# Third graph layer by pairs of tiles: ScalarE copies 127 fresh columns, VectorE joins the first

**Trace summary.** One profiled execution on the slowest core, in us unless ns is written; L12 is line 12 of the kernel. 1 busy time (PEld: TensorE's weight loads), 2 busy tenths in 40 slices (PEclk: granted clock), 3 DMA queues, 4 the chain that ended last, 5 costly groups with the idle time before them and its releaser, 6 DMA issues. The chain is left out here.

```text
span 4051.1 us, 53630 instructions
## 1 busy us (share of the span) xinstructions
PE 2312.5 (57%) x14300; PEld 1913.8 (47%) x14300; DVE 2779.6 (69%) x7051; ACT 740.4 (18%) x1954; POOL 2188.3 (54%) x2150
## 2 busy tenths in 40 slices
PE   5710666620036208444665555656555888888877
PEld 4510666510025205334565545655544666666654
DVE  3965888994859644877464564444545888888887
ACT  2100100000000001004464310000012333333331
POOL 0876777786067550255777557777432444444441
PEclk7555555855567655657787777677877999999998
DMA  3001332201023110253444243333235555555541
GB/s 121 6 7 34 100 99 84 64 14 40 9 60 61 23 57 7 83 172 74 105 107 105 75 157 104 105 105 104 71 110 149 156 159 159 155 153 153 158 135 38
DMA packets 298084, 372.66 MB, mean 92 GB/s; under 512 B 121189, under 2 KB 218061, under 8 KB 296397
## 3 DMA queue, kind: packets, MB, share of 16 engines
q0 software_dynamic: 87456, 170.60, 16.2%
q1 hardware_dynamic: 208088, 190.22, 15.9%
q10 hardware_dynamic: 2373, 9.93, 0.6%
HBM read 342.23 MB, written 33.44 MB: 93 GB/s over the span
## 5 line engine op out<-in xcount | busy, mean ns | idle before, releaser
L1546 DVE TENSOR_TENSOR acc<-acc,ps 128x256 f32 x832 | 351.0, 422 | 447.2 <-PE ps L1590 440.0
L1800 POOL DMA_INDIRECT G<-XLD,src_t_sb x368 | 349.9, 951 | 522.6 <-PE ps L2062 438.4
L762 POOL DMA_INDIRECT RECD<-REC,rank_c x416 | 458.4, 1102 | 149.7 <-issue 126.5
L1453 POOL DMA_INDIRECT a_G<-H2D,src_t_sb x416 | 403.8, 971 | 188.9 <-issue 126.5
L1453 POOL DMA_INDIRECT a_G<-WHD,dsts_t x352 | 337.0, 957 | 162.5 <-issue 102.7
L1590 PE MATMUL ps<-a_OH,a_G 128*128 128x128 f32 x1664 | 298.8, 363 | 211.3 <-DMA a_G<-H2D,src_t_sb 203.8
L1590 PEld LDWEIGHTS ps<-a_OH,a_G 128*128 128x128 f32 x1664 | 289.6, 275 | 220.6 <-issue 212.7
L1590 PE MATMUL ps<-HT,a_G 128*128 128x128 f32 x1408 | 250.9, 358 | 161.9 <-ACT a_G L1490 158.0
L1590 PEld LDWEIGHTS ps<-HT,a_G 128*128 128x128 f32 x1408 | 240.2, 268 | 172.6 <-issue 163.9
L2012 PE MATMUL ps<-f_XR,HT 128*128 128x256 f32 x832 | 278.7, 418 | 64.7 <-DMA f_XR<-XRD 64.7
L2060 PE MATMUL ps<-HT,G 128*128 128x128 f32 x1664 | 282.8, 293 | 29.3 <-DVE G L1999 28.7
(11 more groups left out here) (437 smaller groups left out, 4952.9 us busy)
## 6 DMA issues: line engine op xcount, KB each, us to landing
f_XR<-XRD SPq DMA_DIRECT2D x416, 128.0 KB
f_rowb<-LRD SPq DMA_DIRECT2D x104, 256.0 KB, 3.7
sc_lka_picked<-in_src_row_dram SPq DMA_DIRECT2D x26, 512.0 KB
X<-in_src_row_dram SPq DMA_DIRECT2D x26, 512.0 KB
e_lk_row<-DLOW SPq DMA_DIRECT2D x52, 256.0 KB
sc_lka_row<-SLOW SPq DMA_DIRECT2D x34, 256.0 KB, 3.1
lk_row<-SLOW SPq DMA_DIRECT2D x30, 256.0 KB
RECD<-REC,rank_c POOLq DMA_INDIRECT x416, 2.2
```

The costliest lines, as they stand in the source:

```text
L762: e.indirect_dma_start(out=g.RECD[:, :], out_offset=IOA(ap=g.rank_c[:, j:j + 1], axis=0), in_=REC[:, j, :], in_offset=None).then_inc(lande ...
L1453: e.indirect_dma_start(out=G[:, s, i, :], out_offset=None, in_=table, in_offset=IOA(ap=index[:, t:t + 1], axis=0))\
L1546: e.tensor_tensor(w, w, g.ps[i % BANKS][:, 0:D].rearrange("p (h n) -> p h n", h=2), ALU.add).then_inc(added, 1)
L1800: e.indirect_dma_start(out=G[:, t % RING, :], out_offset=None, in_=g.XLD[:, :], in_offset=IOA(ap=g.src_t[:, t:t + 1], axis=0))\
```

**Starting point.**

| what | value |
|---|---|
| time, median of 3 | 4050.07 us |
| the profiled execution: its time, its span | 4052.79 us, 4051.1 us |
| busy share of the span: TensorE, VectorE, GpSimd, ScalarE | 57%, 69%, 54%, 18% |
| the same in the layer's steady stretch, 3300 to 3900 us | 89%, 84%, 43%, 37% |
| granted TensorE clock in that stretch | 0.98 of full speed |
| last 32 us (output stage) | from about 4020 us |

**Reference program.**

```python
def _L3_gnn_ref(x, edge_index, edge_attr, W_l, b_l, W_r, b_r, att, bias):
    ...
    x_l = (x @ W_l + b_l).reshape(n, H, C)
    x_r = (x @ W_r + b_r).reshape(n, H, C)
    src, dst = (edge_index[0], edge_index[1])
    x_j = x_l[src]
    g = jax.nn.leaky_relu(x_r[dst] + x_j, NEG_SLOPE)
    alpha = jnp.einsum('ehc,hc->eh', g, att)
    alpha = alpha + jnp.log(edge_attr)[:, None]
    amax = jax.ops.segment_max(alpha, dst, num_segments=n)
    ex = jnp.exp(alpha - amax[dst])
    denom = jax.ops.segment_sum(ex, dst, num_segments=n)
    alpha = ex / (denom[dst] + 1e-16)
    out = jax.ops.segment_sum(x_j * alpha[..., None], dst, num_segments=n)
    return out.reshape(n, H * C) + bias
```

**Change tried.** The stage goes by pairs of tiles on all three engines. VectorE's addition over 3x128 columns is split: ScalarE copies columns 1 to 127 of `SUM` over the window in `acc`, whose columns beyond the first hold nothing yet, and VectorE alone handles the window's first column: `keep` multiplies it by `AL` into a small buffer before the addition, and `join` adds the first column of `SUM`. The scaling by `W` takes two tiles in one instruction. The identity matmul takes two tiles (512 columns) and comes ahead of the one-hot matmuls. `acc` is cleared by one memset on GpSimd at the stage's start instead of 26 small ones on VectorE, and VectorE and ScalarE wait for it. The lag grows from 28 to 32 tiles (34 for the join), one bank moves from `Z` to `SUM`, and the steps of the chain have other places in the loop.

```diff
@@ -1749,7 +1749,7 @@
 
     g = env
     sem = g.sem
-    QUAD, CH, LAG = 4, F3_CHUNK, 28
+    QUAD, CH, LAG = 4, F3_CHUNK, 32
     RING, HR = F3_RING, 16
     RQ, XQ = RING // QUAD, 3
     NQ, NC = ET // QUAD, ET // CH
@@ -1764,6 +1764,7 @@
                                  "raised", "weighed", "w_flipped", "w_kept"))
     bias_in, biased = sem("f3_bias"), sem("f3_biased")
     rescaled, scaled, gathered, added = sem("f3_rescaled"), sem("f3_scaled"), sem("f3_gathered"), sem("f3_added")
+    cleared, copied = sem("f3_cleared"), sem("f3_copied")
     with ExitStack() as own:
         def sb(n, shape, dt=f32):
             return own.enter_context(nc.sbuf_tensor("f3_" + n, shape, dt))
@@ -1787,12 +1788,14 @@
         came = sb("came", [P, 1])
         tail, whole, cin = (sb(x, [1, P]) for x in ("tail", "whole", "cin"))
         ends, last = sb("ends", [1, 2, 8]), sb("last", [1, 8])
-        Z = [g.ps[0], g.ps[1], g.ps[5], g.ps[6]]
-        SUM = [g.ps[2], g.ps[3], g.ps[4]]
+        kept = sb("kept", [P, 2, 3])
+        Z = [g.ps[0], g.ps[1], g.ps[5]]
+        SUM = [g.ps[2], g.ps[3], g.ps[4], g.ps[6]]
         ROWS = g.ps[7]
         with nc.Block() as block:
             @block.gpsimd
             def _(e):
+                e.memset(acc[:, :, :], 0.0).then_inc(cleared, 1)
                 for q in range(RQ, NQ):
                     e.wait_ge(gathered, QUAD * (q - RQ) + QUAD)
                     for i in range(QUAD):
@@ -1860,30 +1863,49 @@
 
                 near_turned(0)
                 turn_hot(0)
-                for t in range(ET + LAG):
-                    c, r = (t - 2) // CH - 1, (t - 2) % CH
-                    if 0 <= c < NC:
-                        if r == 6:
-                            e.wait_ge(gap, c + 1)
-                            e.activation(DE[:, :], DE[:, :], ACT.Exp).then_inc(raised, 1)
-                        if r == 8:
...
-                            e.activation(AL[:, c % 2, :], ROWS[:, 400:448], ACT.Copy).then_inc(w_kept, 1)
+                e.wait_ge(cleared, 1)
+
+                def copy(n):
+                    e.wait_ge(gathered, n + 1)
+                    if n >= 1:
+                        e.wait_ge(copied, n)
+                    e.activation(acc[:, :, bass.ds(places[n % QUAD] + 1, P - 1)],
+                                 SUM[n % 4][:, 0:3 * P].rearrange("p (k f) -> p k f", k=3)[:, :, 1:P],
+                                 ACT.Copy).then_inc(copied, 1)
+
+                for t in range(0, ET + LAG + 4, 2):
+                    b, c, u = t - LAG - 2, t // CH - 1, t % CH // 2
+                    if 0 <= b < ET:
+                        if b % QUAD == 0:
+                            _, places = nc.values_load_multi_w_load_instructions(
+                                g.base_d[0:1, b:b + QUAD], engines=[mybir.EngineType.Activation],
+                                min_val=0, max_val=NP - 1,
+                                skip_runtime_bounds_check_because="a window starts at the node of one of its edges")
+                        copy(b)
+                    if u == 5 and 0 <= c < NC:
+                        e.wait_ge(gap, c + 1)
+                        e.activation(DE[:, :], DE[:, :], ACT.Exp).then_inc(raised, 1)
                     q, n = t // QUAD + 1, t - LAG + 2 * QUAD
                     if t % QUAD == 0 and q < NQ:
                         near_turned(q)
                     if 0 <= n < ET:
                         near_own(n)
-                    if t % QUAD == 1 and q < NQ:
+                        near_own(n + 1)
+                    if t % QUAD == 0 and q < NQ:
                         turn_hot(q)
-                    if n % QUAD == 0 and QUAD <= n <= ET:
-                        spread(n // QUAD - 1)
+                    if t % QUAD == 2 and 0 <= n < ET:
+                        spread(n // QUAD)
+                    if 0 <= b < ET:
+                        copy(b + 1)
+                    if u == 6 and 0 <= c < NC:
+                        e.wait_ge(w_flipped, c + 1)
+                        if c >= 2:
+                            e.wait_ge(scaled, (c - 1) * CH)
+                            e.wait_ge(gathered, (c - 1) * CH)
+                        e.activation(W[:, c % 2, :], ROWS[:, P:2 * P], ACT.Copy)
+                        if c >= 2:
+                            e.wait_ge(rescaled, (c - 1) * CH)
+                        e.activation(AL[:, c % 2, :], ROWS[:, 400:448], ACT.Copy).then_inc(w_kept, 1)
 
             @block.vector
             def _(e):
@@ -1891,7 +1913,7 @@
 
                 def bend(t):
                     e.wait_ge(summed, t + 2)
-                    e.scalar_tensor_tensor(R[:, t // 2 % 2, :, :], Z[t // 2 % 4][:, :].rearrange("p (i f) -> p i f", i=2),
+                    e.scalar_tensor_tensor(R[:, t // 2 % 2, :, :], Z[t // 2 % 3][:, :].rearrange("p (i f) -> p i f", i=2),
                                            0.0, bc_mid(att[:, :], 2), ALU.max, ALU.mult).then_inc(bent, 2)
 
                 def score(t):
@@ -1971,96 +1993,107 @@
                                      bc_last(lanes[:, 4:8], 32), ALU.add))
                 e.sem_inc(consts, 1)
                 e.wait_ge(scale_ready, 1)
-                for t in range(ET + LAG + 1):
-                    a = t - LAG
-                    if t < ACCW // P:
-                        e.memset(acc[:, :, t * P:(t + 1) * P], 0.0).then_inc(added, 1)
-                    if t % 2 == 0 and 2 <= t <= ET:
-                        score(t - 2)
-                    c, r = (t - 2) // CH - 1, (t - 2) % CH
-                    if 0 <= c < NC:
-                        chain(c, r)
-                    if 0 <= a < ET:
-                        if a % QUAD == 0:
+                e.wait_ge(cleared, 1)
+
+                def keep(n):
+                    e.wait_ge(copied, n)
+                    if n >= 1:
+                        e.wait_ge(added, n)
+                    e.tensor_tensor(kept[:, n % 2, :], acc[:, :, bass.ds(places[n % QUAD], 1)],
+                                    AL[:, n // CH % 2, n % CH:48:CH], ALU.mult).then_inc(rescaled, 1)
+
+                def join(n):
+                    e.wait_ge(copied, n + 1)
+                    e.wait_ge(rescaled, n + 1)
+                    e.tensor_tensor(acc[:, :, bass.ds(places[n % QUAD], 1)], kept[:, n % 2, :],
+                                    SUM[n % 4][:, 0:3 * P:P], ALU.add).then_inc(added, 1)
+
+                def weigh(n):
+                    e.wait_ge(w_kept, n // CH + 1)
+                    v = G[:, n % RING:n % RING + 2, 0:D].rearrange("p t (h f) -> p t h f", h=8)
+                    w = W[:, n // CH % 2, :].rearrange("p (h t) -> p t h", t=CH)[:, n % CH:n % CH + 2, :]
+                    e.tensor_tensor(v, v, w[:, :, :, None].to_broadcast([P, 2, 8, D // 8]), ALU.mult)\
+                        .then_inc(scaled, 2)
+
+                for t in range(0, ET + LAG + 4, 2):
+                    b, n, c, u = t - LAG - 2, t - LAG + 2, t // CH - 1, t % CH // 2
+                    if 0 <= b < ET:
+                        if b % QUAD == 0:
                             _, places = nc.values_load_multi_w_load_instructions(
-                                g.base_d[0:1, a:a + QUAD], engines=[mybir.EngineType.DVE],
+                                g.base_d[0:1, b:b + QUAD], engines=[mybir.EngineType.DVE],
                                 min_val=0, max_val=NP - 1,
                                 skip_runtime_bounds_check_because="a window starts at the node of one of its edges")
-                        at = places[a % QUAD]
-                        first, window = acc[:, :, bass.ds(at, 1)], acc[:, :, bass.ds(at, P)]
-                        e.wait_ge(added, ACCW // P + a)
-                        e.wait_ge(w_kept, a // CH + 1)
-                        e.tensor_tensor(first, first, AL[:, a // CH % 2, a % CH:48:CH][:, :, None], ALU.mult)\
-                            .then_inc(rescaled, 1)
-                    if 0 <= a + 1 < ET:
-                        n = a + 1
-                        e.wait_ge(w_kept, n // CH + 1)
-                        v = G[:, n % RING, 0:D].rearrange("p (h f) -> p h f", h=8)
-                        e.tensor_tensor(v, v, bc_last(W[:, n // CH % 2, n % CH:P:CH], D // 8), ALU.mult).then_inc(scaled, 1)
-                    if 0 <= a < ET:
-                        e.wait_ge(gathered, a + 1)
-                        e.wait_ge(rescaled, a + 1)
-                        e.tensor_tensor(window, window, SUM[a % 3][:, 0:3 * P].rearrange("p (k f) -> p k f", k=3),
-                                        ALU.add).then_inc(added, 1)
-                    if t % 2 == 1 and t < ET:
-                        bend(t - 1)
+                        keep(b)
+                    if 0 <= n < ET:
+                        weigh(n)
+                    if 0 <= b < ET:
+                        join(b)
+                    if 2 <= t <= ET:
+                        score(t - 2)
+                    if 0 <= b < ET:
+                        keep(b + 1)
```

(87 more changed lines are left out.)

**After the run.** Change in run time: -3.5%.

The kernel after takes 3909.64 us (median of four, 3906.14 to 3912.20) against 4049.04 us: ratio 0.9653, 95% interval 0.9636 to 0.9670, so 3.5% faster. The profiled execution took 3912.2 us, its span 3910.5 us. (The 4049.04 us are the median of four executions of the kernel before; with the first three of them it was 4050.07.)

A forecast was written before the change was run, and what follows sets the result against it. VectorE and TensorE were both taken as near their limit, with TensorE setting the pace after. 0.58 us on some 200 pairs gave 116 us, less 20 us at the ends, about 95 us: 3957 us, range 3920 to 4008.

The forecast's parts named there:

- VectorE falls from 3.72 to 2.8 us a pair: Third layer's steady stretch: 1.94 us a pair of joins and scalings leaves VectorE, 1.00 us comes in; about 2.8 us busy.
- ScalarE has room for the copies: Steady stretch: two copies a pair of 3x127 elements, 0.58 us each, bring ScalarE from 1.62 to 2.8 us, still free.
- TensorE sets the pace: Steady stretch: with VectorE at about 2.8 us a pair, TensorE becomes the limit, at an estimated 3.4 us between chains.
- The reading that VectorE runs without a gap there: Pairs between two chains, before: 3.66 us each, VectorE without a gap, TensorE's weight loads idle 0.21 us at the start.
- A pair without a chain step falls from 3.66 to 3.4 us: Pairs between two chains: TensorE keeps its columns, loses two identity loads and waits once instead of twice; 3.66 to 3.4 us.
- one wait a pair instead of two: TensorE between chains: waiting once a pair instead of twice, part of the estimated fall from 3.66 to 3.4 us.
- The chain's surcharge falls from 0.77 to 0.45 us a pair: Score chain of each 16 tiles: less VectorE work beside it and steps placed with slack cut 0.77 us to about 0.45.
- Sum of both: Steady stretch, pair plus chain: 3.85 us a pair against 4.43, 0.58 us on some 200 pairs, 116 us.
- Start and end cost 20 us: Stage's ends: clearing the sums on GpSimd ahead of VectorE's loop and six tiles more lag add an estimated 20 us together.
- The rival: In-order queues make hand-overs and chain stand one behind another: 4.5 us a pair, kernel 4085 us; chance of slower 0.05.

**Why the direction was right and the size was not.**

**Main cause.** The gain of 139 us is for the most part VectorE's relief at the score chain. Before, two wide joins of 0.551 us and two scalings a pair stood in VectorE's in-order queue, so that the chain's small steps, which each 16 tiles go back and forth between VectorE and TensorE, came late, and TensorE's loads stood idle for them: 64.9 us in 500 us. With the copy moved to ScalarE alone, everything else as before, the kernel took 3932.0 us, a gain of 120 us, and the same waits were 21.3 us in 500. The pair schedule with the join left on VectorE took 3974.4 us, a gain of 77 us, and its three waits for the chain were still 43.4 us in 500. The two overlap (120 + 77 is more than 139), since both remove the same waits until TensorE is at its floor, the time of its own work.

**A smaller part: the clock.** In the kernel before, after 6 of the 14 chains in a stretch of 500 us the granted clock fell from 2.4 to 1.2 GHz for a few matmuls, behind TensorE's idle time; the mean of the stretch was 0.98 of full speed. After the change it was 1.00. A period of 16 tiles without such a dip took 34.9 us before, the mean period 35.5 us. An estimate from this is 0.55 us a chain, 14 of the 139 us. The forecast had no term for it.

**VectorE falls from 3.72 to 2.8 us a pair.** Right: 2.76 us measured, 442.2 us busy in 160 pairs.

**ScalarE has room for the copies.** Right, with a smaller number: 0.480 us a copy against an estimated 0.58, in all 2.48 us a pair against 2.8. The Trainium skill's page "ScalarE: Activation LUTs", section "What ACT_TABLE_LOAD costs", gives 186 ns plus 0.833 ns an element for such an instruction with immediate scale and bias. An estimate from that page is 503 ns for 381 elements, and the trace agrees within 5%.

**TensorE sets the pace.** Right: it is busy 599.7 of 600 us after. But it already set the pace in the pairs without a chain step before. The reading that VectorE runs without a gap there was wrong: the timeline before shows it waiting 0.21 us a pair for TensorE's sums, ahead of the second join.

**A pair without a chain step falls from 3.66 to 3.4 us.** Wrong. It takes 3.64 to 3.66 us before and after. 3.66 us was TensorE's floor already: with the copy alone, where VectorE is busy only 75% of the time and the matmuls are the same, such a pair takes 3.65 us. The 0.21 us ahead of a load was read as time to be won, and two loads of the identity as a cost. With the identity matmul parted again into two per pair the kernel took 3911.7 us against 3909.6, and the pair stayed at 3.66 us: the loads cost nothing that shows in the period. The Trainium skill's page "TensorE: Matmul & The Clock Gate", section "Step-by-step: what each phase is for", says that the next tile's weights load while this tile's matmul runs. The trace agrees: two loads more a pair left the pair at 3.66 us. The forecast's other reason, one wait a pair instead of two, brought nothing either.

**The chain's surcharge falls from 0.77 to 0.45 us a pair.** This is the term that the forecast had most wrong. The mechanism was right, the size was not: it fell to 0.10 us (3.75 less 3.65). It was taken for VectorE work that partly stays. It was mostly TensorE waiting for VectorE's queue (0.49 us a pair of idle matmuls, and about 0.07 by the clock), a loss that vanishes as soon as the input is there first; what remains is TensorE's own transposes. With the copy alone it fell to 0.20 us (30.86 us for 16 tiles). With these transposes behind the sums, in the kernel before, only 38 us came back; part of that gain was lost again to the clock, which was 0.96 in that run. With them one place too early, in the kernel after, the time was 4100.0 us. So nearly all of the surcharge goes when VectorE is light, unless the step stands too early.

**Sum of both.** 3.75 us a pair instead of the forecast 3.85, against 4.43 before: 0.68 us on 208 pairs are 141 us. That the sum came within 0.10 us is luck: the pair without a chain step was put 0.25 us too low (52 us on 208 pairs), the surcharge 0.35 us too high (73 us), and the two errors nearly cancel.

**Start and end cost 20 us.** Wrong in size. The memset on GpSimd (8.4 us) did not delay the first bend (3074.1 us against 3074.4), and the first scaling came 5.3 us later; the tail from the last bend to the last join became 4.2 us shorter in spite of six tiles more lag. Together 1 us. That a tile there costs VectorE less would account for the shorter tail, but no run shows it.

Net, the forecast fell short in three places: 0.10 us a pair on 208 pairs (21 us), 19 us at the ends, and 200 pairs counted for 208 (5 us). That is 45 of the 47 us between 3957 and 3910; the forecast's own terms, 95 us off 4050, give 3955. The rival, that hand-overs between the engines stand one behind another and the kernel takes 4085 us, did not come about in the kernel as changed. With TensorE's chain steps one place early the kernel took 4100.0 us, so a small error in their places would have cost as much as the rival said.

**What to carry to other kernels.**

Where two engines exchange small steps in in-order queues, look at what stands ahead of the small step in the producer's queue, not at the producer's mean load: a queue with 12% idle time (the schedule with the join on VectorE) still made TensorE wait 43.4 us in 500. A stretch of the trace without the exchange shows the floor of the other engine, the least time that its own work takes; the gap between the mean period and that floor (here 0.77 us of 4.43) bounds what such a change can win (0.68 of it was won), and a saving of loads or waits inside the floor is not to be added until a trace shows that they are exposed. Give the consumer's step its place after work that does not depend on the same hand-over. When TensorE waits often, compare its granted clock too: a run that waits less can lose part of the gain there.

**What the runs showed of the hardware that was not expected.**

- Merging two identity matmuls of 256 columns into one of 512 changed nothing: 3.66 and 3.64 us a pair, with 0.21 us idle shown ahead of the pair's first load in both. Idle time shown on the weight-load row is no sign that TensorE could go faster: its matmul row was busy 599.7 of 600 us at the same time.
- The share of the loads tells a full queue from a waiting one only between kernels with the same loads. After the change the loads were busy 399.2 us of 600, 67%, and before, with waits in each chain, 394.8 us of 600, 66%, because two loads a pair are gone. With the identity matmul parted again, so that a pair has as many loads as before, they were busy 382.7 us of 500, 77%. The matmul row was busy 89% before and 100% in both of the others.
- TensorE's granted clock fell from 2.4 to 1.2 GHz behind some of the chain's idle times. In the kernel before, TensorE's matmuls idled 1.87 us ahead of a chain step at 3484.0 us; from 3485.2 us on the clock was at the lower level, and a group of four matmuls of the sums took 1.20 us instead of 0.71. From 3200 to 3700 us this came after 6 of 14 chains before, after 11 of 14 with the steps behind the sums, where matmuls idled less in all (31.9 us of 500 against 55.2), and after none with the copy alone, with the join back on VectorE, or in the kernel after. So the total of idle time did not decide it. What did is not shown.
- A copy of 3x127 elements from a bank of sums took ScalarE 480 ns on average in 319 cases, and the addition of three columns took VectorE 151 ns, about a quarter of the 551 ns of the wide one.
